# Attention of a language-model tower: how rows with vanished softmax entries are looked for

## Chip, cores and metric

The kernel runs on one core of one Trainium2 chip. The metric is the device time of one execution in microseconds. The engines are named as in the profile: PE (TensorE), ACT (ScalarE), DVE (VectorE), POOL (GpSimd), SP (SyncE, which here only issues DMAs).

## The reference, cut to what matters

An embedding and an RWKV block come first, then this attention, then a routed mixture of experts. The change lies in the attention alone. `x` is 8 sequences of 1024 tokens with 128 features; there are 8 heads of 16 features.

```python
def _attn_level(x, w_qkv, b_qkv):
    ...
    scores = jnp.einsum('bhtd,bhsd->bhts', q, k) * D ** (-0.5)
    attn = jax.nn.softmax(scores, axis=-1)
    max_ent = jnp.log(jnp.float32(T))
    entropy = jnp.mean(-jnp.sum(attn * jnp.log(attn), axis=-1) / max_ent)
    out = jnp.einsum('bhts,bhsd->bhtd', attn, v)
    ...
def _fractal(x, w_qkv, b_qkv, depth):
    out, entropy = _attn_level(x, w_qkv, b_qkv)
    if depth < MAX_DEPTH:
        gate = (entropy < ENTROPY_THRESHOLD).astype(x.dtype)
        deeper = _fractal(out, w_qkv, b_qkv, depth + 1)
        return out + gate * deeper
    return out
```

A softmax entry that is so small that it vanishes in float32 makes `attn * log(attn)` NaN, so that the gate is 0 and no deeper level counts. The kernel must therefore know, for each level, the entropy and whether any entry vanished.

## The kernel before

`stage_attention` runs a hardware loop over at most 5 levels, each under a test of the flag `active`; with the inputs of the reference two levels run. A level is 32 **slots**, one for each sequence and pair of heads: slot s works on pair p = s mod 4 of sequence s // 4. A slot is 16 **steps**; step i is one head half and one tile of 128 keys or queries. Three things are done in each step, for different slots:

- PE makes `scoreT` (keys by queries, `scores_T`) for the next step; ACT takes its exponential into `pt`, two halves of 128x512 (L1049); PE multiplies it with `v_aug` into `psV` (`products`). `v_aug` holds values, keys and a column of ones, so that `psV` also gives the softmax sum and what the entropy needs.
- PE makes `score` (queries by keys, `unit`) for the slot after next; the buffer is double, and `unit` i waits until DVE has reduced unit i-2 (`score_free`). DVE takes the row maximum (L861) and, while the flag `seek` is set, the row minimum (L860), which is what tells vanished entries. `look_for_zero` sets `seek` to 0 once a row with a vanished entry is known.
- One use of the single buffer `misc` in PSUM, from the list `uses_at`: projections (`x`, `q`, `t`), turned outputs (`o0`, `p1`), the turned maxima (`m`). PE fills it, ACT or DVE empties it.

In slots with p = 1, eight projections `t0` to `t7` (steps 8 to 15) are added, and `qa`, `qb` are at steps 3 and 5; in all others they are at steps 1 and 3. ACT takes the first bfloat16 part of the projection two steps after its use, and when both halves are there POOL makes the other two parts (`split`, L780 to L783: three operations of 64x1024), in the 29 slots that project a pair for later. The order of each engine's work is written out by hand and is that of the code: what stands behind a waiting instruction on its engine waits too. Before slot 0, `body` runs two stretches of 16 units each without any exponentials, the first with minima in every level. At the end of a level the entropy is summed and the flag set.

DVE and POOL both read and write SBUF; DVE also reads PSUM. `pair`, `unit` and `step` are used in this sense below.

Of the kernel before, what the change touches and what calls it, by code (L numbers as in the profile page):

```python
# [551 lines left out]
LN_LEAST = -87.33654475055310  # L552
# [15 lines left out]
FIRST_USES = ["x0", "x1", "q0a", "q0b", "t0", "t1", "t2", "t3", "q1a", "q1b", "t4", "t5", "t6", "t7", "q2a", "q2b", "m0"]  # L568
# [5 lines left out]
def uses_at(s, i):  # L574
# [26 lines left out]
def stage_attention(nc, io, X_tok, ACC, ident, ident_bf, parts_dram):  # L601
    with ExitStack() as ctx:
# [15 lines left out]
        rest = sb("rest", [4 * HD, SEQ])  # L618
# [94 lines left out]
        with nc.Block() as block:  # L713
# [55 lines left out]
            def _(pool):  # L769
# [68 lines left out]
            def _(dve):  # L838
                dve.memset(active[:, :], 1).then_inc(active_set, 1)
                dve.memset(mn[:, :, :], 0.0).then_inc(misc_free, BEGIN)  # L840
# [5 lines left out]
                for r in range(PAIRS):  # L846
                    last = dve.memset(v_aug[r][:, :, :, ONE_AT:ONE_AT + 1], 1.0)
# [1016 lines left out]
```

## Time and profile before

| | us |
|---|---|
| median of 3 runs | 3953.49 (3953.35 to 3955.45) |
| profiled execution, its own time | 3950.96 |
| its span | 3949.2 |
| busy: PE / DVE | 2973.8 (75%) / 2949.1 (75%) |
| busy: ACT / POOL | 1634.1 (41%) / 1056.9 (27%) |

```profile
## 2 busy tenths in 40 slices
PE   2544534688888888898886899999999999555352
DVE  6888984999999999999983766666666665388324
ACT  1422321244444454444453355555555555433110
POOL 4434322111211121122111122122122121055563
PEclk7766766699999999999997799999999999777576
```

One slice is 98.7 us. The attention fills slices 7 to 34 or so: the first level up to slice 21, the second from slice 22 on. The page gives means over both levels, so that the stretches have to be read apart.

### The profile page before, as it was taken

Reading aid. Unit: us, or ns where it says so; the run is one execution under the profiler, and the core shown is the slowest. Engines: PE = TensorE matmul, PEld = TensorE weight load, DVE = VectorE, ACT = ScalarE, POOL = GpSimd, SP = SyncE. Lnnn points to the kernel's source line nnn. Section 1 sums busy time; section 2 is a strip of 40 time slices with the busy share of each in tenths; the row PEclk is TensorE's granted clock in tenths of the full one; section 3 lists DMA queues with packets and bytes.
Section 4 is the critical chain, followed back from the end, with each engine's and each line's share of the span. In section 5 each row is a group of like instructions: output and inputs, shape, how many; then the busy total and the mean of one; then the engine's idle time right before and its main releaser. Section 6 shows DMA issues by size and latency. Waiting matters only on the chain. (4 is left out here: it accounts for less than half of the span.)

```text
span 3949.2 us, 43947 instructions
## 1 busy us (share of the span) xinstructions
PE 2973.8 (75%) x11349; PEld 980.5 (25%) x11349; DVE 2949.1 (75%) x5125; ACT 1634.1 (41%) x2787; POOL 1056.9 (27%) x932
## 2 busy tenths in 40 slices
PE   2544534688888888898886899999999999555352
PEld 1222221122222222222221222222222222233131
DVE  6888984999999999999983766666666665388324
ACT  1422321244444454444453355555555555433110
POOL 4434322111211121122111122122122121055563
PEclk7766766699999999999997799999999999777576
DMA  1400000010010011001100011110110110000235
GB/s 40 161 5 11 5 0 22 27 30 25 25 35 27 25 29 31 27 25 31 32 13 24 26 37 29 33 37 26 37 35 27 37 32 19 5 23 9 63 99 156
DMA packets 138464, 136.71 MB, mean 35 GB/s; under 512 B 40059, under 2 KB 104601, under 8 KB 138176
## 3 DMA queue, kind: packets, MB, share of 16 engines
q1 hardware_dynamic: 127936, 122.28, 11.1%
q0 software_dynamic: 10240, 11.25, 1.0%
q8 instruction: 100, 1.64, 0.2%
q14 instruction: 188, 1.54, 0.1%
HBM read 79.44 MB, written 63.05 MB: 36 GB/s over the span
## 5 line engine op out<-in xcount | busy, mean ns | idle before, releaser
L1049 ACT ACTIVATE s_pt<-s_scoreT 128x512 f32<-128x512 f32 x2048 | 1107.7, 593 | 961.7 <-PE s_scoreT L1125 776.1
L861 DVE TENSOR_REDUCE s_mx<-s_score 128x1 f32<-128x1024 f32 x1024 | 1242.8, 1218 | 317.8 <-PE s_score L1111 313.6
L1131 PE MATMUL s_psV<-s_pt,s_v_aug 128*64 128x512 f32 x4096 | 1119.8, 625 | 0.5
L1111 PE MATMUL s_score<-s_ka,s_qa 96*128 96x512 bf16 x2048 | 642.0, 396 | 156.2 <-DVE s_mx L861 135.6
L1125 PE MATMUL s_scoreT<-s_qa,s_ka 99*128 99x512 bf16 x2048 | 623.8, 386 | 68.3 <-ACT s_pt L1049 68.3
L860 DVE TENSOR_REDUCE s_mn<-s_score 128x1 f32<-128x1024 f32 x528 | 641.0, 1214 | 42.2 <-PE s_score L1111 36.8
L780 POOL TENSOR_TENSOR s_parts<-s_qk,s_parts 64x1024 bf16<-64x1024 f32 x64 | 135.8, 2121 | 1312.0 <-ACT s_parts L1035 1312.0
L1125 PEld LDWEIGHTS s_scoreT<-s_qa,s_ka 99*128 99x128 bf16 x2048 | 137.1, 98 | 731.5 <-ACT s_pt L1049 549.6
L1131 PEld LDWEIGHTS s_psV<-s_pt,s_v_aug 128*64 128x64 f32 x4096 | 203.9, 135 | 439.7 <-issue 412.7
L1111 PEld LDWEIGHTS s_score<-s_ka,s_qa 96*128 96x128 bf16 x2048 | 183.6, 99 | 487.4 <-DVE s_mx L861 282.7
L1030 ACT ACTIVATE s_qk<-s_misc,s_b_qk 64x512 f32<-64x512 f32 x128 | 87.3, 682 | 338.4 <-PE s_misc L1102 338.4
L798 POOL COPY s_v_aug<-s_qkv 128x256 f32<-128x256 f32 x64 | 25.4, 397 | 647.8 <-DVE X_tok L908 614.3
L1102 PE MATMUL s_misc<-s_xT,s_w_qk 128*64 128x512 f32 x256 | 153.8, 687 | 7.2 <-ACT s_qk L1030 3.1
L1374 POOL DMA_INDIRECT slot_x<-s_rows,s_slot_b x128 | 128.0, 1000 | 114.8 <-DVE s_slot_b L1492 75.5
L1687 POOL DMA_INDIRECT pair_y<-s_ye,s_xe x128 | 125.1, 977 | 73.7 <-issue 38.5
L433 ACT ACTIVATE s_hB<-s_psB,s_vecs 128x1024 f32<-128x1024 f32 x8 | 9.6, 1206 | 314.7 <-PE s_psB L472 314.7
L783 POOL TENSOR_TENSOR s_parts<-s_rest,s_parts 64x1024 bf16<-64x1024 f32 x64 | 135.8, 2122 | 9.7 <-issue 1.0
L1098 PE MATMUL s_misc<-s_w_tm,s_xT 128*128 128x384 f32 x256 | 130.2, 594 | 10.1 <-DVE s_qkv L894 6.8
L781 POOL TENSOR_TENSOR s_rest<-s_qk,s_parts 64x1024 f32<-64x1024 f32 x64 | 135.7, 2120 | 0.0
L1742 DVE TENSOR_TENSOR s_gT<-s_sg,s_psH 128x256 f32<-128x256 f32 x32 | 13.5, 421 | 157.2 <-ACT s_sg L1732 157.2
L894 DVE TENSOR_TENSOR s_qkv<-s_misc,s_b_tm 128x384 f32<-128x384 f32 x128 | 70.5, 550 | 73.6 <-PE s_misc L1098 73.6
L472 PE MATMUL s_psB<-ident,s_fk 128*128 128x128 f32 x64 | 15.8, 428 | 142.0 <-DVE s_fk L279 142.0
(240 smaller groups left out, 3105.0 us busy)
## 6 DMA issues: line engine op xcount, KB each, us to landing
parts_dram<-s_parts SPq DMA_DIRECT2D x64, 384.0 KB, 3.5
s_ka<-parts_dram SPq DMA_DIRECT2D x128, 96.0 KB
s_qa<-parts_dram SPq DMA_DIRECT2D x128, 96.0 KB
slot_x<-s_empty SPq DMA_DIRECT2D x16, 516.0 KB, 7.0
s_xe<-slot_x SPq DMA_DIRECT2D x32, 258.0 KB, 2.8
pair_y<-s_empty SPq DMA_DIRECT2D x16, 512.0 KB, 6.9
s_ka<-parts_dram SPq DMA_DIRECT2D x128, 64.0 KB
s_qa<-parts_dram SPq DMA_DIRECT2D x128, 64.0 KB
```

The costliest lines, as they stand in the source:

```text
L780: pool.tensor_tensor(parts[:, 1, :], qk32[:, :], parts[:, 0, :], ALU.subtract)
L781: pool.tensor_tensor(rest[:, :], qk32[:, :], parts[:, 0, :], ALU.subtract)
L783: pool.tensor_tensor(parts[:, 2, :], rest[:, :], parts[:, 1, :], ALU.subtract).then_inc(parts_ready, 1)
L860: dve.tensor_reduce(mn[:, r, i:i + 1], score[:, i % 2, :, :], AX.XY, ALU.min)
L861: dve.tensor_reduce(mx[:, r, i:i + 1], score[:, i % 2, :, :], AX.XY, ALU.max).then_inc(score_free, 1)
L1049: act.activation(pt[:, h, i % 2, :], scoreT[:, h, :], ACT.Exp, scale=SCALE).then_inc(exp_done, 1)
L1098: pe.matmul(misc[:, 0:3 * D], xT[:, bass.ts(j, P)], w_tm[:, :], start=True, stop=True).then_inc(misc_full, 1)
L1102: pe.matmul(misc[0:4 * HD, :], w_qk[:, p, :], xT[:, bass.ts(half, HALF)], start=True, stop=True).then_inc(misc_full, 1)
L1111: last = pe.matmul(score[:, i % 2, half, :], qa[r][0:KROWS, h, bass.ts(t, P)], ka[r][0:KROWS, h, bass.ts(half, HALF)], start=True, stop=True)
L1125: pe.matmul(scoreT[:, h, :], ka[p][:, h, bass.ts(t, P)], qa[p][:, h, bass.ts(th, HALF)], start=True, stop=True).then_inc(scoreT_full, 1)
L1131: last = pe.matmul(psV[h * VW:(h + 1) * VW, :], v_aug[p][:, t, h, :], pt[:, h, i % 2, :], start=(t == 0), stop=(t == TPB - 1))
L1374: pool.indirect_dma_start(out=slot_x, out_offset=bass.IndirectOffsetOnAxis(ap=slot_b[:, k, j:j + 1], axis=0), in_=rows[k][:, j, :], in_off ...
```

## The change

The minimum over the scores is dropped at all times. In its place stands a certificate. DVE reduces each unit to 32 group maxima of 32 keys each (`mg`), still one instruction over 1024 elements, and `join_groups` makes the row maximum of them behind step 15, and the gaps between group maxima and row maximum. ACT takes the exponential of the gaps (step 2 of the next slot), POOL the squares of queries and keys (`squares`, ahead of its other work of the slot). `bound_lows`, behind step 5, bounds the softmax sum by the 32 gaps and compares the room left above the smallest normal number with the product of the norms of query and key; PE turns the four columns of `cert` (use `c`, step 9) and `judge_lows` sets `fail`. Only if the certificate fails for a pair and no vanished entry has been found (`found`) does the general path run in the next slot: DVE keeps a running minimum over the exponentials `pt` (`lowest`) and folds it with `find_zeros` after steps 7 and 15; ACT then waits for `pt_read` before it writes `pt` anew. Without it `pt_read` is raised by 16 at once. The test of `seek` moves two steps ahead of the slot's end: steps 14 and 15 of a slot are issued by DVE behind the test of the next one, in the same order as before.

```diff
-V_AT, ONE_AT, K_AT = 0, HD, 2 * HD
-
-LN_ZERO = LN_LEAST - 1.0
+V_AT, K_AT, ONE_AT, ONES = 0, HD, 2 * HD, 2 * HD
+LEAST = 2.0 ** -126
+GROUPS = 32
+NEAR, FAR = 2.0, 16.0
+LN_ROOM = 126 * math.log(2.0) - 0.1 - math.log(SEQ / GROUPS) - (math.log(FAR) - 1.0)
+NEAR_LESS = math.log(FAR) - math.log(NEAR)
+NORM_SLACK = 1.002
+LEAD = 2
 BEGIN = 1
...
+    if s < SLOTS - 1 and i == 9:
+        uses += ["c"]
...
         pool.tensor_tensor(parts[:, 1, :], qk32[:, :], parts[:, 0, :], ALU.subtract)
-        pool.tensor_tensor(rest[:, :], qk32[:, :], parts[:, 0, :], ALU.subtract)
         pool.drain()
-        pool.tensor_tensor(parts[:, 2, :], rest[:, :], parts[:, 1, :], ALU.subtract).then_inc(parts_ready, 1)
+        pool.tensor_tensor(qk32[:, :], qk32[:, :], parts[:, 0, :], ALU.subtract)
+        pool.drain()
+        pool.tensor_tensor(parts[:, 2, :], qk32[:, :], parts[:, 1, :], ALU.subtract).then_inc(parts_ready, 1)
         pool.drain()
...
+    def squares(r, count):
+        pool.drain()
+        wait_apart(pool, sq_free, count + BEGIN, preset)
+        keys = v_aug[r][:, :, :, K_AT:K_AT + HD]
+        pool.tensor_tensor(sq[:, 0, :, :, :], q_tm[r][:, :, :, :], q_tm[r][:, :, :, :], ALU.mult)
+        pool.tensor_tensor(sq[:, 1, :, :, :], keys, keys, ALU.mult).then_inc(sq_ready, 1)
+
     def slot(s, level):
         b, p = divmod(s, PAIRS)
         last = b == BATCH - 1
+        if with_max(s):
+            squares((p + 1) % PAIRS, level * SLOTS + s + 1)
...
+        squares(0, level * SLOTS)
...
-    def reduce_unit(r, i, count, with_min):
+    def reduce_unit(r, i, count):

         dve.wait_ge(score_full, count)
-        if with_min:
-            dve.tensor_reduce(mn[:, r, i:i + 1], score[:, i % 2, :, :], AX.XY, ALU.min)
-        dve.tensor_reduce(mx[:, r, i:i + 1], score[:, i % 2, :, :], AX.XY, ALU.max).then_inc(score_free, 1)
-
-    def look_for_zero(r):
-
-
-        dve.tensor_tensor(span[0:1, :], mn[0:1, r, :], mx[0:1, r, :], ALU.subtract)
-        dve.drain()
-        dve.tensor_scalar(span[0:1, :], span[0:1, :], SCALE, LN_ZERO, ALU.mult, ALU.is_ge)
-        dve.drain()
-        dve.tensor_reduce(seek[:, :], span[0:1, :], AX.X, ALU.min)
-        dve.drain()
+        dve.tensor_reduce(mg[:, i, :], score[:, i % 2, :, :].rearrange("p b n -> p (b n)").rearrange("p (g n) -> p g n", g=GROUPS),
+                          AX.X, ALU.max).then_inc(score_free, 1)
+
+    def join_groups(r):
+
+        dve.drain()
+        dve.tensor_reduce(mx[:, r, :], mg[:, :, :], AX.X, ALU.max)
+        dve.drain()
+        dve.tensor_tensor(gap[:, :, :], mg[:, :, :],
+                          mx[:, r, :].rearrange("p (n o) -> p n o", o=1).broadcast_to([P, 2 * TPB, GROUPS]),
+                          ALU.subtract).then_inc(gap_ready, 1)
+        dve.drain()
+
+    def bound_lows(r, number):
+
+
+        dve.wait_ge(sq_ready, number + 1)
+        dve.tensor_reduce(norms[:, :, :, :], sq[:, :, :, :, :], AX.X, ALU.add).then_inc(sq_free, 1)
+        dve.wait_ge(gap_done, number + 1)
+        dve.tensor_reduce(zb[:, :], gap[:, :, :], AX.X, ALU.add)
+        dve.tensor_scalar(room[:, :, :].rearrange("p h t -> p (h t)"), mx[:, r, :], -SCALE, LN_ROOM, ALU.mult, ALU.add)
+        dve.drain()
+        dve.tensor_scalar(zn[:, :], zb[:, :], 1.0 / NEAR, -NEAR_LESS, ALU.mult, ALU.add)
+        dve.drain()
+        dve.scalar_tensor_tensor(out=zb[:, :], in0=zb[:, :], scalar=1.0 / FAR, in1=zn[:, :], op0=ALU.mult, op1=ALU.min)
+        dve.drain()
+        dve.tensor_tensor(room[:, :, :].rearrange("p h t -> p (h t)"), room[:, :, :].rearrange("p h t -> p (h t)"), zb[:, :],
+                          ALU.subtract)
+        dve.drain()
+        dve.tensor_scalar(rq[:, :, :], norms[:, 0, :, :].rearrange("p t h -> p h t"), 1e-30, None, ALU.add)
+        dve.tensor_reduce(cert[:, 0:2], norms[:, 1, :, :].rearrange("p t h -> p h t"), AX.X, ALU.max)
+        dve.drain()
+        dve.reciprocal(rq[:, :, :], rq[:, :, :])
+        dve.scalar_tensor_tensor(out=room[:, :, :], in0=room[:, :, :], scalar=0.0, in1=room[:, :, :],
+                                 op0=ALU.max, op1=ALU.mult)
+        dve.drain()
+        dve.tensor_tensor(room[:, :, :], room[:, :, :], rq[:, :, :], ALU.mult)
+        dve.drain()
+        dve.tensor_reduce(cert[:, 2:4], room[:, :, :], AX.X, ALU.min, negate=True).then_inc(cert_ready, 1)
+
+    def judge_lows(count):
+
+        dve.wait_ge(misc_full, count)
+        dve.tensor_reduce(worst[:, :], misc[0:1, :].rearrange("p (k n) -> p k n", k=4), AX.X, ALU.max).then_inc(misc_free, 1)
+        dve.drain()
+        dve.scalar_tensor_tensor(out=fails[:, :], in0=worst[:, 0:2], scalar=SCALE * SCALE * NORM_SLACK, in1=worst[:, 2:4],
+                                 op0=ALU.mult, op1=ALU.add)
+        dve.drain()
+        dve.tensor_reduce(fail[:, :], fails[:, :], AX.X, ALU.max)
+        dve.drain()
+        dve.tensor_scalar(fail[:, :], fail[:, :], 0.0, None, ALU.is_gt)
+        dve.drain()
+
+    def choose_seek():
+
+        dve.tensor_tensor(seek[:, :], fail[:, :], found[:, :], ALU.is_gt)
+        dve.drain()
+
+    def lowest(i, count):
+        dve.wait_ge(exp_done, count * 2 + BEGIN)
+        tile = pt[:, :, i % 2, :]
+        if i % TPB == 0:
+            dve.tensor_copy(low[:, :, :], tile).then_inc(pt_read, 1)
+        elif i % TPB < TPB - 1:
+            dve.tensor_tensor(low[:, :, :], low[:, :, :], tile, ALU.min).then_inc(pt_read, 1)
+        else:
+            dve.tensor_tensor(low[:, :, :], low[:, :, :], tile, ALU.min)
+            dve.drain()
+            dve.wait_ge(pv_done, count + BEGIN)
+            find_zeros(tile)
...
+    def find_zeros(spare):
+        for h in range(2):
+            near, far = slice(64 * h, 64 * (h + 1)), slice(64 * (1 - h), 64 * (2 - h))
+            first, at = slice(64 * h, 64 * h + 32), slice(64 * h + 32, 64 * h + 64)
+            dve.tensor_copy(spare[near, 0, :], low[far, h, :])
...
+            dve.scalar_tensor_tensor(out=spare[at, 0, :], in0=psV[at, :], scalar=LEAST, in1=spare[at, 0, :],
+                                     op0=ALU.mult, op1=ALU.is_gt)
...
+        dve.memset(tick[:, :], 0.0).then_inc(pt_read, 1)
...
+        if with_unit(s):
+            reduce_unit((p + 2) % PAIRS, i, (g + 2) * STEPS + i + 1)
+            if i == STEPS - 1:
+                join_groups((p + 2) % PAIRS)
...
+            elif name == "c":
+                judge_lows(count)
+                choose_seek()
...
+        if i == 0 and with_max(s):
+
+            split_max((p + 1) % PAIRS, s + 1)
+        if i == 5 and with_max(s):
+            bound_lows((p + 1) % PAIRS, g + 1)
+    def share(s, level, with_min):
+        if not with_min:
+            dve.memset(tick[:, :], 0.0).then_inc(pt_read, STEPS)
+        if s > 0:
+            for i in range(STEPS - LEAD, STEPS):
+                step(s - 1, i, level)
         for i in range(STEPS):
+            if with_min:
+                lowest(i, g * STEPS + i + 1)
+            if i < STEPS - LEAD or s == SLOTS - 1:
+                step(s, i, level)
         if s == SLOTS - 1:
+            half_done(s % PAIRS, 1, s // PAIRS, use(level, s, "o1") + 1)
+        if with_min:
+            choose_seek()
+        with dve.If(dve.value_load(seek[0:1, 0:1], min_val=0, max_val=1) > 0):
+            share(s, level, True)
+        with dve.Else():
+            share(s, level, False)
...
+        join_groups(0)
         split_max(0, 0)
-        look_for_zero(0)
         copy_max(first_use(level, "m0") + 1)
+        bound_lows(0, level * SLOTS)
         base = level * (SLOTS * STEPS) + STEPS
-        with dve.If(dve.value_load(seek[0:1, 0:1], min_val=0, max_val=1) > 0):
-            for i in range(STEPS):
-                reduce_unit(1, i, base + i + 1, True)
-        with dve.Else():
-            for i in range(STEPS):
-                reduce_unit(1, i, base + i + 1, False)
+        for i in range(STEPS):
+            reduce_unit(1, i, base + i + 1)
+            if i == 1:
+                judge_lows(first_use(level, "c0") + 1)
+                choose_seek()
+        join_groups(1)
...
         dve.wait_ge(ln_done, level + 1)
-        dve.tensor_tensor(all_min[:, :, :], all_min[:, :, :], all_max[:, :, :], ALU.subtract)
-        dve.tensor_tensor(all_dot[:, :, :], all_max[:, :, :], all_dot[:, :, :], ALU.subtract)
-        dve.drain()
         dve.scalar_tensor_tensor(out=all_dot[:, :, :], in0=all_dot[:, :, :], scalar=SCALE,
                                  in1=all_z[:, :, :], op0=ALU.mult, op1=ALU.add)
-        dve.scalar_tensor_tensor(out=all_min[:, :, :], in0=all_min[:, :, :], scalar=SCALE,
-                                 in1=all_z[:, :, :], op0=ALU.mult, op1=ALU.subtract)
-        dve.drain()
-        dve.tensor_scalar(all_min[:, :, :], all_min[:, :, :], LN_LEAST, None, ALU.is_lt)
-        dve.tensor_reduce(sums[:, 0:1], all_dot[:, :, :], AX.XY, ALU.add)
-        dve.drain()
-        dve.tensor_reduce(sums[:, 1:2], all_min[:, :, :], AX.XY, ALU.add).then_inc(sums_ready, 1)
+        dve.drain()
+        dve.tensor_copy(sums[:, 1:2], seen[:, :])
+        dve.tensor_reduce(sums[:, 0:1], all_dot[:, :, :], AX.XY, ALU.add).then_inc(sums_ready, 1)
...
+    def raise_gaps(count):
+
+        act.wait_ge(gap_ready, count)
+        act.activation(gap[:, :, :], gap[:, :, :], ACT.Exp, scale=SCALE).then_inc(gap_done, 1)
...
             act.wait_ge(pv_done, g * STEPS + max(i - 1, 0) + BEGIN)
+            act.wait_ge(pt_read, g * STEPS + max(i - 1, 0) + BEGIN)
...
+            if i == 2 and with_max(s):
+                raise_gaps(g + 2)
...
+    def turn_cert(count, ready):
+        pe.wait_ge(cert_ready, ready)
+        pe.wait_ge(misc_free, count + BEGIN)
+        for k in range(4):
+            last = pe.transpose(misc[0:1, bass.ts(k, P)], cert[:, k:k + 1], ident[:, :])
+        last.then_inc(misc_full, 1)
```

## Rows read from the trace of the kernel before

**Rows 1.** Page, part 5: groups of instructions; count | busy us, mean ns | idle before.
```profile
L861 DVE TENSOR_REDUCE s_mx<-s_score 128x1 f32<-128x1024 f32 x1024 | 1242.8, 1218 | 317.8 <-PE s_score L1111 313.6
L860 DVE TENSOR_REDUCE s_mn<-s_score 128x1 f32<-128x1024 f32 x528 | 641.0, 1214 | 42.2 <-PE s_score L1111 36.8
```

**Rows 2.** Busy us (instructions) in windows: PE, PEld, DVE, ACT, POOL; clock, DMA, GB/s.
```profile
2332.81:2368.74 35.93, 34.66 (x144) 9.82 (x142) 23.07 (x37) 20.54 (x38) 8.02 (x7) 1.00 0.13 34
2404.28:2447.20 42.92, 41.84 (x168) 13.80 (x167) 27.55 (x46) 21.59 (x40) 8.03 (x7) 1.00 0.11 29
760.34:2060.20 1299.86, 1148.20 (x4401) 306.61 (x4401) 1241.05 (x1735) 624.56 (x1153) 241.35 (x207) 0.97 0.10 28
2216.24:3339.13 1122.89, 1085.29 (x4404) 317.88 (x4404) 723.50 (x1166) 624.26 (x1153) 241.22 (x207) 1.00 0.12 32
```

**Rows 3.** Timeline (start us, us), second level, a slot with p = 2.
```profile
2640.81 0.60 PE L1111 MATMUL s_score<-s_ka,s_qa 96*128 96x512 bf16 x2
2641.45 1.23 DVE L861 TENSOR_REDUCE s_mx<-s_score 128x1 f32<-128x1024 f32 x1 [0.76 <-PE s_score L1111]
...
2646.80 0.60 PE L1111 MATMUL s_score<-s_ka,s_qa 96*128 96x512 bf16 x2
...
2649.31 1.08 PE L1131 MATMUL s_psV<-s_pt,s_v_aug 128*64 128x512 f32 x4
...
2651.29 1.08 PE L1131 MATMUL s_psV<-s_pt,s_v_aug 128*64 128x512 f32 x4
...
2653.75 1.08 PE L1131 MATMUL s_psV<-s_pt,s_v_aug 128*64 128x512 f32 x4
```

**Rows 4.** Timeline of POOL in the same slot.
```profile
2640.99 2.12 POOL L780 TENSOR_TENSOR s_parts<-s_qk,s_parts 64x1024 bf16<-64x1024 f32 x1 [28.33 <-ACT s_parts L1035]
2643.08 2.12 POOL L781 TENSOR_TENSOR s_rest<-s_qk,s_parts 64x1024 f32<-64x1024 f32 x1
2645.34 2.12 POOL L783 TENSOR_TENSOR s_parts<-s_rest,s_parts 64x1024 bf16<-64x1024 f32 x1
2647.74 0.72 POOL L790 TENSOR_TENSOR ACC<-ACC,X_tok 128x256 f32<-128x256 f32 x1 [0.28 <-issue]
```

**Rows 5.** Timeline, three places where DVE and POOL both work on SBUF.
```profile
79.05 2.33 POOL L236 TENSOR_TENSOR ACC<-ACC 128x1024 f32<-128x1024 f32 x1
79.65 1.76 DVE L275 TENSOR_SCALAR s_veps<-s_mv 128x8 f32<-128x8 f32 x1
...
189.13 3.35 POOL L230 TENSOR_TENSOR s_xr<-s_e,s_vs 128x1024 f32<-128x1024 f32 x1
190.35 3.21 DVE L329 TENSOR_TENSOR s_xk<-s_xk,s_e 128x1024 f32<-128x1024 f32 x1
...
2018.56 0.73 POOL L790 TENSOR_TENSOR ACC<-ACC,X_tok 128x256 f32<-128x256 f32 x1 [23.62 <-DVE X_tok L908]
2018.68 0.63 DVE L915 TENSOR_TENSOR s_dots<-s_dots,s_rz 128x8 f32<-128x8 f32 x1
```

**Rows 6.** Timeline: two DVE operations on 16 elements with a drain between.
```profile
2632.65 0.17 DVE L876 TENSOR_SCALAR s_mparts<-s_mx 128x16 bf16<-128x16 f32 x1
2632.90 0.18 DVE L878 SCALAR_TENSOR_TENSOR s_mrest<-s_mx,s_mparts 128x16 f32<-128x16 f32 x1
```

**Rows 7.** Groups of DVE instructions, 640 to 3400 us.
```profile
L911 DVE TENSOR_REDUCE s_dots<-s_prod 128x8 f32<-128x128 f32 x128 | 35.5, 278 | 0.2
L995 DVE SCALAR_TENSOR_TENSOR s_all_dot<-s_all_dot,s_all_z 128x512 f32<-128x512 f32 x2 | 1.4, 692 | 0.1
```

**Rows 8.** Timeline, PE behind its longest wait in the first level's slots.
```profile
2024.47 0.60 PE L1111 MATMUL s_score<-s_ka,s_qa 96*128 96x512 bf16 x2 [3.59 <-DVE s_mx L861]
...
2028.28 1.37 PE L1131 MATMUL s_psV<-s_pt,s_v_aug 128*64 128x512 f32 x4
```

**Rows 9.** Timeline: end of the first level's sums; the second level's second stretch of units.
```profile
2113.34 0.69 DVE L992 TENSOR_TENSOR s_all_min<-s_all_min,s_all_max 128x512 f32<-128x512 f32 x1 [0.70 <-ACT s_all_z L1081]
...
2117.18 0.69 DVE L1003 TENSOR_REDUCE s_sums<-s_all_min 128x1 f32<-128x512 f32 x1
...
2193.80 18.83 DVE L861 TENSOR_REDUCE s_mx<-s_score 128x1 f32<-128x1024 f32 x16 [0.74 <-PE s_score L1111]
```

More of the change, by code:

```diff
@@ L1 @@
+import math
 from contextlib import ExitStack
@@ L625, in stage_attention @@
         oT = sb("oT", [P, 2, HALF])
+        mg = sb("mg", [P, 2 * TPB, GROUPS])
+        gap = sb("gap", [P, 2 * TPB, GROUPS])
+        zb = sb("zb", [P, 2 * TPB])
+        zn = sb("zn", [P, 2 * TPB])
         mx = sb("mx", [P, PAIRS, 2 * TPB])
-        mn = sb("mn", [P, PAIRS, 2 * TPB])
+        sq = sb("sq", [P, 2, TPB, 2, HD])
+        norms = sb("norms", [P, 2, TPB, 2])
+        room = sb("room", [P, 2, TPB])
+        rq = sb("rq", [P, 2, TPB])
+        cert = sb("cert", [P, 4])
+        worst = sb("worst", [1, 4])
+        fails = sb("fails", [1, 2])
+        fail = sb("fail", [1, 1])
+        found = sb("found", [1, 1])
+        seen = sb("seen", [P, 1])
+        seen_now = sb("seen_now", [P, 2])
+        low = sb("low", [P, 2, HALF])
+        tick = sb("tick", [1, 1])
         mrest = sb("mrest", [P, 2 * TPB])
@@ L829, in body @@
                             wait_apart(pool, misc_free, first_use(level, "t7") + 1 + BEGIN, preset)
-                            values(0)
-                            values(1)
+                            for v in range(2):
+                                values(v)
                         split(level * SLOTS + r + 1)
+                    squares(0, level * SLOTS)
                     each_slot(level, slot)
@@ L839, in _ @@
                 dve.memset(active[:, :], 1).then_inc(active_set, 1)
-                dve.memset(mn[:, :, :], 0.0).then_inc(misc_free, BEGIN)
+                dve.memset(found[:, :], 0.0).then_inc(misc_free, BEGIN)
+                dve.memset(seen[:, :], 0.0).then_inc(pt_read, BEGIN)
+                dve.memset(fail[:, :], 0.0).then_inc(sq_free, BEGIN)
                 for r in range(PAIRS):
@@ new lines, in find_zeros @@
+                def find_zeros(spare):
[4 more added lines that the diff above has]
+                        dve.drain()
+                        dve.tensor_tensor(low[near, h, :], low[near, h, :], spare[near, 0, :], ALU.min)
+                        dve.drain()
+                        dve.tensor_copy(spare[at, 0, :], low[first, h, :])
+                        dve.drain()
+                        dve.tensor_tensor(spare[at, 0, :], low[at, h, :], spare[at, 0, :], ALU.min)
+                        dve.drain()
+                        dve.scalar_tensor_tensor(out=spare[at, 0, :], in0=psV[at, :], scalar=LEAST, in1=spare[at, 0, :],
+                                                 op0=ALU.mult, op1=ALU.is_gt)
+                        dve.drain()
+                        dve.tensor_reduce(seen_now[at, 0:1], spare[at, 0, :], AX.X, ALU.max)
+                        dve.drain()
+                        dve.tensor_tensor(seen[at, :], seen[at, :], seen_now[at, 0:1], ALU.max)
+                        dve.drain()
+                    for h in range(2):
+                        dve.tensor_copy(worst[0:1, 0:1], seen[64 * h + 32:64 * h + 33, :])
+                        dve.drain()
+                        dve.tensor_tensor(found[:, :], found[:, :], worst[0:1, 0:1], ALU.max)
+                        dve.drain()
+                    dve.memset(tick[:, :], 0.0).then_inc(pt_read, 1)
@@ L922, in half_done, with step @@
                                         zs[:, :, :].rearrange("p h t -> p (h t)"))
-                        dve.tensor_copy(all_dot[:, bass.ds(b * PAIRS + p, 1), :].rearrange("p o n -> p (o n)"),
-                                        dots[:, :, :].rearrange("p h t -> p (h t)"))
+                        dve.tensor_tensor(all_dot[:, b * PAIRS + p, :], mx[:, p, :], dots[:, :, :].rearrange("p h t -> p (h t)"), ALU.subtract)
                         dve.drain()
-                def steps(s, level, with_min):
+                def step(s, i, level):
@@ L1078, in body @@
                             first_part(half)
+                    raise_gaps(level * SLOTS + 1)
                     each_slot(level, slot)
```

68 lines of the change are left out of this document (29 added, 39 removed).

## Prediction, made before the changed kernel ran

> **What bounds the kernel now.** I read the page first: maxima and minima alone are 1884 us of DVE, and there are 1024 maxima but 528 minima [rows 1]. 528 is 512 + 16: the first level takes a minimum in each of its 512 units, the second only in the 16 units of its first pair. So the two levels are read apart, by windows from the first `split_max` of the slots to that of slot 30, 30 slots each [rows 2]. The reader is to see that the first takes 1299.9 us with DVE busy 1241 (95%), the second 1122.9 with PE busy 1085 (97%) and DVE 723. The first level is set by DVE, the second by PE, and what dropping the minima can give in the slots is the difference, 177.0 us, not the 641 us of the minima: behind DVE stands PE at once.
>
> How a slot of the second level runs decides the rest. In a slot with p = 2 unit 5 starts on PE at 2640.81, its maximum runs from 2641.45 for 1.23 us, and unit 8 starts at 2646.80, 5.99 us behind unit 5 [rows 3]. An ordinary step is 1.98 us of PE (the products start at 2649.31 and 2651.29), one with four turned tiles 2.46 (2651.29 to 2653.75) [rows 3]. Unit 8 needs the maximum of unit 6. Whatever DVE does between the maxima of 5 and 6 is covered by 5.99 less the end of maximum 5 (1.87) less maximum 6 (1.2): 2.9 us of cover, and all that is longer stalls PE, on the path.
>
> **The change part by part.** All is summed against the profiled execution's own time, 3950.96 us, 0.06% under the median of 3953.49.
>
> *Minima in slots*, taken away: -177.0 (above). Bound: if the first level's stalls were all due to them; the second level, which has none, shows it.
>
> *Minima in the two stretches ahead of slot 0*: three stretches lose 16 minima of 1.13 to 1.21 us each, 54 us at most. The second stretch of the first level is nothing but DVE (16 maxima alone take 18.83 us [rows 9], so the minima were another 16 to 19). The first stretches carry four projections and two `q` projections on PE and are followed by `join_groups`, `split_max`, and the new `bound_lows`, which waits for POOL's squares behind its third `split`. I take 16 + 2 + 2 = -20, bounds -10 and -50.
>
> *End of a level*: from 2113.34 to the end of the last sum at 2117.87 are 4.5 us [rows 9]; two operations of 0.69 and a copy stay. -3 for each level, -6.
>
> *Group maxima*: the same 1024 elements with 32 results in place of one. No row has 32 results; the nearest is 8 results from 128 elements, 278 ns, against 692 ns for 512 elements [rows 7]: 414 ns for 384 elements, 1.08 ns each, which leaves 140 ns for the 128-element one to begin with, as for any. Eight results cost nothing to be seen; I take 0 and bound it by 0.05 us, covered by DVE's idle third in the second level. The leading two steps and the moved test of `seek` leave the order as it was: 0. `join_groups` (two operations of 512, 1.5 us) falls where PE waits at the slot's border: 0. ACT's exponential of 512 gaps falls into its idle time in step 2 (ACT is busy 20.5 of 35.9 us [rows 2]): 0.
>
> *Use `c`*: four turned columns of `cert` with the identity as moving operand. The nearest row is four turned tiles, 2.46 - 1.98 = 0.48 us of PE [rows 3]. On the path in every slot.
>
> *`bound_lows`* is the term that decides. Without anyone in the way: two reductions over 512 elements at 0.69 [rows 7] and eight stages on 16 elements 0.25 apart (2632.65, 2632.90 [rows 6]) are 3.4 us against 2.9 of cover, a stall of 0.5. But POOL is not away. In the slots with p = 0, 2 and 3 its `split` starts 0.18 us behind unit 5 and holds three operations of 2.12 us, then one of 0.72 (2640.99 to 2648.46) [rows 4], and behind these come now the two of `squares`. Three places show what DVE does then [rows 5]: an operation on 8 elements with one SBUF operand takes 1.76 us, to 81.41, where POOL's ends at 81.38; one on two SBUF operands 0.63, to 2019.31, where POOL's ends at 2019.29; and one of 1024 elements 3.21, which is POOL's remaining 2.13 and then its own. DVE is held until POOL's instruction ends, and POOL's next one until DVE's is through. (The Trainium skill, SBUF — State Buffer, section Who interferes with whom, says the same more sharply: whoever issues first has the shared pair of ports for the whole instruction, the other blocks fully; copies and operations with a scalar take the pair as well as those with two SBUF inputs, reductions never. The three places agree; no run so far shows 16 elements beside a 64x1024 operation.) Seven of the small operations of `bound_lows` are of these kinds. In time behind unit 5: the reductions end at 3.1; the first small one waits for `split`'s second, to 4.6; the second slips into the drain between; the third waits for `split`'s third, to 6.9; the fifth waits for `add_output`, to 7.8; the last two wait for the squares, to 9.2 or 9.6. Maximum 6 then ends at 10.2 to 11.0 and unit 8 starts there and not at 5.99: a stall of 4.2 to 5.0, I take 4.6. Bounds: 3.5 if DVE is free as soon as `split` is done, 5.8 if each of the seven waits.
>
> *The clock* follows. Behind a wait of 3.59 us PE ran at the lower of its two levels: from 2024.47 to 2028.28 it did what takes 2.5 us at the higher, and products took 1.37 instead of 1.08 [rows 3, 8], a loss of some 1.6 us with what follows. For a wait of 4.6 us I take 1.9, bounds 0 and 2.3.
>
> So a slot with p = 0, 2 or 3 and a `split` costs 0.48 + 4.6 + 1.9 = 7.0 us more (4.0 to 8.6). There are 22 in a level; slot 0 of the second level is counted apart: 43 x 7.0 = +301 (172 to 370).
>
> *Slots with p = 1*: `qb` is at step 5, `split` starts some 5 us behind unit 5, when `bound_lows` is through. There `t1` shares step 9 with `c` and waits until DVE has reduced 512 elements of `misc`, 0.69 and the semaphores. 0.48 + 0.87 = 1.35, for 14 slots +19 (7 to 40). The four late slots without `split`: +2.
>
> *The general path.* Worked out from the reference's own inputs by the formula of the diff in float32: in the first level all 32 pairs pass, the closest (slot 9) at 0.99 of its room; in the second all fail, with hundreds of thousands of vanished entries in the first pair. So only slot 0 of the second level runs it. DVE then has 16 passes of 1024 over `pt` (1.2 each, twice the 0.69 less one start), 14 maxima, about 18 us of `find_zeros` and 8 of the rest: 62, with waits on POOL 68, against 35.9 [rows 2]. +32, bounds +20 and +55.
>
> Sum: -177 - 20 - 6 + 301 + 19 + 2 + 32 = +151. 3950.96 + 151 = 4102, and with the 2.5 us to the median 4104.
>
> **The rivals.**
>
> *DVE is not held.* If operations of 16 elements slip past POOL's, `bound_lows` stalls PE for 0.5 and the clock stays: 43 x 0.98 = 42 in place of 301, and 27 for the general path: 3840, faster by 2.9%. For it: all held operations in the trace stand beside operations on 128 partitions, `split` is on 64, and no DVE operation of the kind stands beside a `split`. Against it: in three of three places, of two kinds of DVE operation, 8 elements were enough. The point from which it decides is 3.5 us for each of the 43 slots; under that the change is faster.
>
> *The clock stays up.* All as forecast, but PE isn't lowered: 43 x 1.9 = 82 less, 4022.
>
> *DVE gets several operations between two of POOL's.* The stall is 3.5 or less; with the lower clock's 1.6 at most and the larger gain ahead of slot 0, 3950 to 4020.
>
> *The certificate doesn't do what it says.* If it fails on the chip in the first level, each of 30 slots pays 25 us more than a contended one: 4850. Slot 9 alone: 25 more.
>
> (The Trainium skill, TensorE: Matmul & The Clock Gate, section HAM oscillation, tells that waits of PE which recur in each turn of a loop make each burst begin at the low clock. By it the second of these rivals is out and the 1.9 us stand; rows 8 show one such wait only.)
>
> **How the numbers follow.** Forecast as summed, with the clock's loss: 0.60. Clock stays: 0.15. Several operations: 0.06, of which 0.02 within 0.2%. Not held: 0.15. Certificate: 0.02. Clock and stall otherwise: 0.02. The likeliest case's own range is 3975 to 4190 (43 x 4.0 to 43 x 8.6, and the other terms' ends in part). The range of 8 in 10 leaves out only the not-held case and the failed certificate, and goes down to 3935 for the gain ahead of slot 0: 3935 to 4190. 0.2% is 8 us, about what a measurement of this kernel tells from no change; faster by more 0.17, within 0.03, slower 0.80.
>
> **What would show it.** In the windows of 30 slots: both levels near 1285 us, with PE's clock under 1 in the second level too; if not held, both near 1155. The small operations of `bound_lows` with means of 0.5 to 1 us and maxima near 2.1; if not held, 0.17. PE's wait on DVE for `score` some 4 to 5 us in 43 slots, none in the slots with p = 1. `lowest` 16 times, `find_zeros` twice. 32 results: the maximum still 1.22 us. Minima gone, and the second stretch ahead of slot 0 shorter by 16 us in the first level. The forecast is wrong if POOL's `split` no longer starts beside unit 5, or if DVE's operations pass it.

## The result and the profile after

The kernel after takes 4135.5 us (median of 4 runs, 4134.7 to 4137.5), the kernel before 3953.4 (4 runs, 3951.9 to 3955.5): a ratio of 1.046, 95% interval 1.0443 to 1.0479. The forecast was 4104 with the range 3935 to 4190 and 0.80 for slower. The profiled execution took 4134.7, 183.8 more than that of before, where the sum gave 151.

From the page of the kernel after, its parts 1 and 5:

```profile
PE 3045.9 (74%) x11605; PEld 1023.1 (25%) x11605; DVE 2911.4 (70%) x5701; ACT 1667.2 (40%) x2851; POOL 1134.9 (27%) x1060
...
L897 DVE TENSOR_REDUCE s_mg<-s_score 128x32 f32<-128x1024 f32 x1024 | 1232.3, 1221 | 367.5 <-PE s_score L1260 332.8
...
L1260 PE MATMUL s_score<-s_ka,s_qa 96*128 96x512 bf16 x2048 | 662.5, 407 | 229.8 <-DVE s_mg L897 216.8
```

The minima are gone, and 32 results in place of one cost nothing: 1221 ns against 1218 [rows 1]. PE waits longer for DVE's maxima, 217 us in all. Before it was 136 us, by this row of the page of before:

```profile
L1111 PE MATMUL s_score<-s_ka,s_qa 96*128 96x512 bf16 x2048 | 642.0, 396 | 156.2 <-DVE s_mx L861 135.6
```

In the slots of the second level these waits of more than 0.3 us came to 0.9 us before the change and come to 101 us after it.

The same 30 slots of each level as in [rows 2], by windows, with slot 0 of the second level apart (us; busy time of PE, PEld, DVE, ACT and POOL; then PE's granted clock, the DMA share and GB/s):

```profile
740.07:2039.43 1299.36, 1149.12 (x4513) 330.47 (x4514) 963.91 (x1705) 639.19 (x1182) 277.86 (x267) 0.95 0.10 28
2185.56:2263.14 77.58, 42.72 (x149) 11.20 (x149) 64.10 (x109) 22.42 (x42) 8.61 (x5) 0.76 0.06 16
2263.14:3523.84 1260.70, 1116.46 (x4373) 321.33 (x4375) 932.73 (x1651) 618.02 (x1143) 270.32 (x262) 0.95 0.10 28
```

In the first level DVE fell from 1241 to 964 us busy and the time stayed at 1299: everything gained is given back inside the slots. In the second, which had nothing to gain, 1122.9 became 1338.3. No engine is full any more; what sets the time is a wait that recurs.

A slot is called contended here when POOL's `split` runs beside `bound_lows`: p = 0, 2 or 3, with a `split`. One of them (slot 4 of the second level, p = 0; its unit 5 starts at 2403.21) on DVE, in order of time:

```profile
2403.85 1.22 DVE L897 TENSOR_REDUCE s_mg<-s_score 128x32 f32<-128x1024 f32 x1 [0.76 <-PE s_score L1260]
2404.99 0.67 DVE L914 TENSOR_REDUCE s_norms<-s_sq 128x32 f32<-128x512 f32 x1
2405.58 0.68 DVE L916 TENSOR_REDUCE s_zb<-s_gap 128x16 f32<-128x512 f32 x1
2406.17 1.64 DVE L917 TENSOR_SCALAR s_room<-s_mx 128x16 f32<-128x16 f32 x1
2407.89 0.18 DVE L919 TENSOR_SCALAR s_zn<-s_zb 128x16 f32<-128x16 f32 x1
2408.14 1.95 DVE L921 SCALAR_TENSOR_TENSOR s_zb<-s_zb,s_zn 128x16 f32<-128x16 f32 x1
2410.16 0.18 DVE L923 TENSOR_TENSOR s_room<-s_room,s_zb 128x16 f32<-128x16 f32 x1
2410.41 0.61 DVE L926 TENSOR_SCALAR s_rq<-s_norms 128x16 f32<-128x16 f32 x1
...
2411.16 0.25 DVE L929 RECIPROCAL s_rq<-s_rq 128x16 f32<-128x16 f32 x1
2411.33 0.50 DVE L930 SCALAR_TENSOR_TENSOR s_room<-s_room 128x16 f32<-128x16 f32 x1
2411.91 0.49 DVE L933 TENSOR_TENSOR s_room<-s_room,s_rq 128x16 f32<-128x16 f32 x1
...
2412.59 2.36 DVE L897 TENSOR_REDUCE s_mg<-s_score 128x32 f32<-128x1024 f32 x2
```

POOL in the same stretch:

```profile
2403.39 2.12 POOL L805 TENSOR_TENSOR s_parts<-s_qk,s_parts 64x1024 bf16<-64x1024 f32 x1 [5.68 <-ACT s_parts L1174]
2405.65 2.12 POOL L807 TENSOR_TENSOR s_qk<-s_qk,s_parts 64x1024 f32<-64x1024 f32 x1
2407.92 2.13 POOL L809 TENSOR_TENSOR s_parts<-s_qk,s_parts 64x1024 bf16<-64x1024 f32 x1
2410.27 0.72 POOL L816 TENSOR_TENSOR ACC<-ACC,X_tok 128x256 f32<-128x256 f32 x1 [0.22 <-issue]
2411.19 0.61 POOL L832 TENSOR_TENSOR s_sq<-s_q_tm 128x256 f32<-128x256 f32 x1 [0.20 <-issue]
2411.76 0.61 POOL L833 TENSOR_TENSOR s_sq<-s_v_aug 128x256 f32<-128x256 f32 x1
```

Five operations of 16 elements take 0.49 to 1.95 us, and each of them ends within 0.05 us of one of POOL's ends (the first two 2407.81 and 2407.77, 2410.09 and 2410.05). They are held: they have begun, and end only when POOL's operation does. (The Trainium skill, SBUF — State Buffer, section Who interferes with whom, has POOL and DVE share one pair of ports, held for the whole instruction; the trace agrees, also in what is left alone: the reductions, and the reciprocal with its one operand, which ran 0.25 us beside the squares.) PE from unit 7 to the use `c`:

```profile
2407.17 0.60 PE L1260 MATMUL s_score<-s_ka,s_qa 96*128 96x512 bf16 x2
...
2408.76 0.61 PE L1281 MATMUL s_scoreT<-s_qa,s_ka 99*128 99x512 bf16 x2
2413.87 1.03 PE L1260 MATMUL s_score<-s_ka,s_qa 96*128 96x512 bf16 x2 [4.51 <-DVE s_mg L897]
2414.84 1.98 PE L1287 MATMUL s_psV<-s_pt,s_v_aug 128*64 128x512 f32 x4
...
2418.56 1.92 PE L1287 MATMUL s_psV<-s_pt,s_v_aug 128*64 128x512 f32 x4
2420.42 0.60 PE L1274 MATMUL s_misc<-ident,s_cert 128*1 128x128 f32 x4
```

Unit 8 starts 10.66 us behind unit 5, in place of 5.99 [rows 3], and its matmuls take nearly twice their time until 2420.42. Windows before and behind the wait (the third number from the end is PE's clock):

```profile
2405.19:2409.37 4.18, 4.18 (x18) 1.02 (x16) 4.03 (x5) 2.70 (x6) 3.90 (x3) 1.00 0.00 0
2413.87:2420.42 6.55, 6.55 (x15) 1.16 (x16) 3.56 (x4) 1.08 (x2) 0.00 (x0) 0.51 0.28 60
```

The same wait stands in all 43 slots that the prediction counted, 3.9 to 4.95 us, mean 4.53. From unit 8 to `c` takes 5.0 to 6.6 us there, mean 5.83; at the higher clock the same work takes 3.52 us (in the run with the filled wait below).

A slot with p = 1 (from 2613.73) shows four more waits; DVE, then PE:

```profile
2626.80 2.14 DVE L933 TENSOR_TENSOR s_room<-s_room,s_rq 128x16 f32<-128x16 f32 x1
...
2652.63 0.06 DVE L1091 MEMSET s_tick<- 1x1 f32 x1 [2.89 <-issue]
```

```profile
2630.41 0.60 PE L1260 MATMUL s_score<-s_ka,s_qa 96*128 96x512 bf16 x2 [1.62 <-DVE s_mg L897]
...
2636.05 0.91 PE L1247 MATMUL s_misc<-s_w_tm,s_xT 128*128 128x384 f32 x2 [0.77 <-DVE s_worst L940]
...
2654.48 0.91 PE L1247 MATMUL s_misc<-s_w_tm,s_xT 128*128 128x384 f32 x2 [0.73 <-DVE s_qkv L1019]
...
2657.88 0.66 PE L1295 MATMUL s_misc<-ident,s_oT 128*128 128x128 f32 x4 [0.62 <-DVE s_qkv L1019]
```

Here the last small operation meets the beginning of the `split` (1.62 us of PE, in 2 of the 14 slots), and `t1` waits behind `c` (0.77, in all 14). DVE stands idle for 2.89 us at the test of `seek` between steps 13 and 14, which delays `t6`, and behind it `t7` (0.73) and `p1` (0.62).

### The profile page after: what moved, and what is told of

It reads as the page before. It is cut to its first block and busy times, and to the rows that moved or that the text cites. A ratio compares the mean times of both kernels' runs of the same rounds, so it can differ in the third digit from the quotient of the medians.

```text
span 4133.0 us, 47616 instructions
## 1 busy us (share of the span) xinstructions
PE 3045.9 (74%) x11605; PEld 1023.1 (25%) x11605; DVE 2911.4 (70%) x5701; ACT 1667.2 (40%) x2851; POOL 1134.9 (27%) x1060
## 5 line engine op out<-in xcount | busy, mean ns | idle before, releaser
L897 DVE TENSOR_REDUCE s_mg<-s_score 128x32 f32<-128x1024 f32 x1024 | 1232.3, 1221 | 367.5 <-PE s_score L1260 332.8
L1287 PE MATMUL s_psV<-s_pt,s_v_aug 128*64 128x512 f32 x4096 | 1162.2, 647 | 10.2 <-ACT s_oT L1179 9.7
L1260 PE MATMUL s_score<-s_ka,s_qa 96*128 96x512 bf16 x2048 | 662.5, 407 | 229.8 <-DVE s_mg L897 216.8
L1281 PE MATMUL s_scoreT<-s_qa,s_ka 99*128 99x512 bf16 x2048 | 637.2, 394 | 83.6 <-ACT s_pt L1195 83.6
L805 POOL TENSOR_TENSOR s_parts<-s_qk,s_parts 64x1024 bf16<-64x1024 f32 x64 | 136.1, 2127 | 1355.2 <-ACT s_parts L1174 1355.2
L1260 PEld LDWEIGHTS s_score<-s_ka,s_qa 96*128 96x128 bf16 x2048 | 198.5, 101 | 532.1 <-DVE s_mg L897 281.2
L1251 PE MATMUL s_misc<-s_xT,s_w_qk 128*64 128x512 f32 x256 | 140.3, 631 | 5.8 <-ACT s_qk L1169 3.1
L807 POOL TENSOR_TENSOR s_qk<-s_qk,s_parts 64x1024 f32<-64x1024 f32 x64 | 136.6, 2134 | 9.1 <-issue 0.2
L809 POOL TENSOR_TENSOR s_parts<-s_qk,s_parts 64x1024 bf16<-64x1024 f32 x64 | 136.0, 2124 | 9.7 <-issue 0.9
L200 POOL TENSOR_TENSOR s_rs<-s_veps,s_exponent 128x8 f32<-128x8 f32 x24 | 40.2, 1675 | 243.0 <-DVE s_veps L276 243.0
```

Of the source, the lines that this page charges most:

```text
L805: pool.tensor_tensor(parts[:, 1, :], qk32[:, :], parts[:, 0, :], ALU.subtract)
L807: pool.tensor_tensor(qk32[:, :], qk32[:, :], parts[:, 0, :], ALU.subtract)
L809: pool.tensor_tensor(parts[:, 2, :], qk32[:, :], parts[:, 1, :], ALU.subtract).then_inc(parts_ready, 1)
L897: dve.tensor_reduce(mg[:, i, :], score[:, i % 2, :, :].rearrange("p b n -> p (b n)").rearrange("p (g n) -> p g n", g=GROUPS), AX.X, ALU.ma ...
L1251: pe.matmul(misc[0:4 * HD, :], w_qk[:, p, :], xT[:, bass.ts(half, HALF)], start=True, stop=True).then_inc(misc_full, 1)
L1260: last = pe.matmul(score[:, i % 2, half, :], qa[r][0:KROWS, h, bass.ts(t, P)], ka[r][0:KROWS, h, bass.ts(half, HALF)], start=True, stop=True)
```

## The experiments

All times are medians of 4 runs or more; the kernel before took 3950.3 to 3952.2 beside them.

**bound_lows three steps earlier**

```diff
-                    if i == 5 and with_max(s):
+                    if i == 2 and with_max(s):
                         bound_lows((p + 1) % PAIRS, g + 1)
...
-                        if i == 2 and with_max(s):
+                        if i == 1 and with_max(s):
                             raise_gaps(g + 2)
```

> bound_lows behind the maximum of unit 2 instead of unit 5, the exponential of the gaps behind step 1 instead of step 2; nothing else is changed. At that place POOL is idle in every slot of the kernel after. Theory (DVE's small operations are held by POOL's split, and the clock falls behind the wait): the 43 waits of PE of 4.5 us and what the lower clock adds behind each (2.2 us) go, 0.3 us each stay for a late maximum of unit 3, and the waits of 1.6 us in slots with p = 1 go: 4135 - 43 x 6.6 - 14 x 1.2 = 3835 us; no operation of bound_lows over 0.4 us but the two long reductions of 0.68. Rival (it is the number and length of its operations with their drains, wherever they stand): a PE wait of about 4 us behind step 2, 4100 us or more.

Measured: 3846.9 us, 0.974 of before (0.9723 to 0.9756). The two operations that had been held longest, by their line (minimum, median and maximum of 64, in ns):

```profile
L917 DVE TENSOR_SCALAR s_room<-s_mx x64: 163/165/276, 710.3 to 3240.5; 128x16 f32<-128x16 f32 x64
...
L921 DVE SCALAR_TENSOR_TENSOR s_zb<-s_zb,s_zn x64: 174/176/177, 711.2 to 3241.0; 128x16 f32<-128x16 f32 x64
```

Before the move their medians were 1637 and 1943 ns. The contended slots of the second level fell from 43.2 to 36.5 us, 0.7 above before (35.7), of which 0.42 are `c`: its step takes 2.40 us of PE in place of 1.98. The number of operations and drains is the same, so that rival is out. The 12 us over the theory are for the greater part the slots with p = 1, which kept their length (45.2 in place of 45.5).

**bound_lows left in place, POOL's split moved behind it**

```diff
                     if with_proj(s):
+                        pool.wait_ge(cert_ready, level * SLOTS + s + 2)
                         split(level * SLOTS + s + 4)
```

> POOL's split of each slot waits until bound_lows of the same slot is through; bound_lows stays behind unit 5. The same operations in the same places on DVE, only POOL's are elsewhere. Theory (held by POOL): bound_lows takes its own 3.4 us, PE waits 0.5 us and the clock stays up: 4135 - 43 x 6.4 - 14 x 1.2 = 3843 us, 3830 to 3870 since split and what hangs on it start some 4 us later. Rival (own length on DVE): 4135 us as before. Rival (the late split delays qa and ka two slots on): waits of PE on the DMA, 3900 or more.

Measured: 3853.1 us, 0.975 (0.9736 to 0.9769). DVE's program is that of after to the instruction; only POOL's place has changed, and 282 us are gone. The first small operation (one line further down in this kernel):

```profile
L918 DVE TENSOR_SCALAR s_room<-s_mx x64: 162/165/278, 710.1 to 3245.0; 128x16 f32<-128x16 f32 x64
```

With the run above, the collision itself is shown as the cause, and not the place of `bound_lows` among the steps. The late `split` cost little (four slots of 37.5, one of 38.1 and one of 39.2 where the rest take 36 to 37).

**PE kept busy while it waits**

```diff
+                        if i == 8 and p != 1 and with_proj(s):
+                            for _ in range(6):
+                                pe.matmul(misc[64:128, 0:3 * D], ident[:, 0:64], w_tm[:, :], start=True, stop=True)
                         if with_unit(s):
```

> Kernel after with six products of 384 columns on PE that nobody reads, ahead of unit 8 in the slots with p other than 1 that have a split: PE works while it waits for the maximum of unit 6. DVE and POOL do what they did, the wait for unit 8 stays where it is. Theory (the lower clock comes from PE's waiting, and costs 2.2 us behind each of the 43 waits): 4135 - 43 x 2.2 = 4040 us, 4030 to 4065 if the six products reach past the maximum by up to 0.5 us; PE's granted clock 1.00 in the slots. Rival (the lower clock is not due to the wait, or costs nothing since DVE is late anyway): 4135 us or more.

Measured: 4039.0 us, 96.5 less than after, 2.2 for each of the 43 waits. The window over the slots of the first level has PE's clock at 1.00 where after had 0.95:

```profile
740.00:2000.00 1260.00, 1198.37 (x4816) 361.25 (x4815) 968.45 (x1723) 645.97 (x1194) 278.29 (x267) 1.00 0.10 29
```

The same place of the same slot, from unit 8 to `c`:

```profile
2361.41 0.60 PE L1260 MATMUL s_score<-s_ka,s_qa 96*128 96x512 bf16 x2 [0.51 <-DVE s_mg L897]
...
2364.93 0.60 PE L1274 MATMUL s_misc<-ident,s_cert 128*1 128x128 f32 x4
```

These are 3.52 us, where the slot of after above took 6.55. So of the 289 us that the first experiment won back, a third was clock. PE's wait for the maximum is not shortened by work that nobody reads; the work behind it is.

**The kernel before without minima**

```diff
-                    if with_min:
-                        dve.tensor_reduce(mn[:, r, i:i + 1], score[:, i % 2, :, :], AX.XY, ALU.min)
```

> Kernel before without any of its 528 minima, nothing else: it leaves out the minima, so the count of vanished probabilities rests on the maxima alone. This is what the change could give at most by dropping them. The prediction's terms: 3953 - 177 in the slots - 20 ahead of slot 0 = 3756 us. From the trace of after, which lost 11.5 us in the first of the stretches ahead of slot 0 where the prediction took 2: 3953 - 177 - 18 - 12 - 15 = 3731 us. Rival (with the minima gone something other than PE sets the first level): over 3780 us.

The kernel leaves out the minima. Measured: 3746.0 us, 0.948 (0.9466 to 0.9498). The 30 slots of both levels:

```profile
731.85:1865.87 1134.02, 1087.60 (x4404) 316.42 (x4404) 739.86 (x1256) 624.27 (x1153) 241.38 (x207) 1.00 0.11 32
2008.76:3132.90 1124.14, 1086.50 (x4404) 317.85 (x4404) 723.15 (x1165) 624.29 (x1153) 241.27 (x207) 1.00 0.11 32
```

PE is at once the bound, as forecast. The slots give 1299.9 - 1134.0 = 165.9, not 177.0, since the first level keeps 10 us over the second. Outside the slots of both levels 40 us are gained, where the prediction took 26 together with the end of a level: the first stretches are shorter by 14 and 15 us.

**The use c moved off t1**

```diff
-    if s < SLOTS - 1 and i == 9:
+    if s < SLOTS - 1 and i == (4 if p == 1 else 9):
         uses += ["c"]
```

On top of the first experiment.

> e1_step2 with the use c in slots with p = 1 at step 4 instead of step 9, where it shares the step with t1; elsewhere it stays at 9. Theory (in these slots PE waits 0.77 us until DVE has reduced the turned columns out of the one bank): the 0.77 us go in 15 slots, 3847 - 12 = 3835 us. Rival (the 1.6 us of DVE that c takes at step 4 come on top of bound_lows at step 2 and delay a maximum): no gain, 3847 to 3860.

Measured: 3831.3 us, 0.970 (0.9683 to 0.9718), 15.6 less than without: slots with p = 1 take 44.2 in place of 45.2. This is the best kernel of the study that computes all that the change computes.

**Lead of zero, lead of one**

```diff
-LEAD = 2
+LEAD = 0
```

`LEAD` is the number of steps by which the test of `seek` stands ahead of the slot's end. Both runs start from the kernel of 3831.3 us.

> e2_c4 with a lead of 0 in place of 2: the test of seek stands between two slots again, as before the change. Theory (DVE stands idle 2 to 3 us at the test, wherever it is; between steps 13 and 14 it delays t6 and t7 in slots with p = 1, PE waits 0.75 and 0.6 us; between two slots PE's wait of 1.27 us hides it): 15 x 1.0 less, 3835 - 15 = 3820 us. Rival (at the border it delays the first maximum and p1 in every slot): 3835 or more, up to 62 x 0.5 more.

Measured: 3951.6 us (10 runs), 120 us more than with a lead of two; the rival holds, and it costs about four times the 0.5 us for each slot that it was given at most. Who waits for DVE's `tick` behind the test, from the list of waits (total, times, longest in us), and the same place on PE's timeline:

```profile
ACT s_pt L1195 <- DVE s_tick L1091: 104.9, 44, 4.1
```

```profile
2423.17 1.07 PE L1251 MATMUL s_misc<-s_xT,s_w_qk 128*64 128x512 f32 x2 [1.64 <-DVE X_tok L1033]
```

With the test between two slots, DVE is idle 3.1 us on average behind `join_groups` (197 us in 63), ACT's exponential of step 2 waits for `tick`, and PE waits until DVE has finished `p1` and freed `misc`: 1.64 us in the slot shown, and there are some 50 such waits. A contended slot takes 38.8 us in place of 36.4.

> e2_c4 with a lead of 1 in place of 2: the test of seek stands between steps 14 and 15. Lead 0 took 3951.6 us, since p1 and ACT's exponentials of step 2 waited for DVE behind the test. Theory (one step of 2 us covers the 1.6 us that PE waited for p1): as lead 2 in the ordinary slots, and t7 alone is delayed in slots with p = 1: 3820 to 3835 us. Rival (join_groups, which now stands between the test and the slot's first maximum, makes DVE late for p1): some 0.5 to 1 us in each slot, 3860 to 3890 us.

Measured: 3869.1 us, 37.8 more than with two: again the rival's time, but not in each slot. 24 us of it lie in the 14 slots behind those with p = 1 (38.9 us in place of 37.2 from PE's first product of one slot to that of the next). There PE waits 1.94 to 2.19 us for `misc` in ten of them, where it was 0.6, as `join_groups` and `t7` stand between the test and `p1`. The rest was not followed.

**No general path**

```diff
-                    dve.tensor_tensor(seek[:, :], fail[:, :], found[:, :], ALU.is_gt)
+                    dve.tensor_scalar(seek[:, :], fail[:, :], 2.0, None, ALU.is_gt)
...
-                    dve.tensor_copy(sums[:, 1:2], seen[:, :])
+                    dve.tensor_copy(sums[0:1, 1:2], fail[:, :])
```

> Kernel after with seek always 0, so that no slot goes the general path; the certificate is worked out as in after, and whether the second level has vanished entries is told by the failed certificate instead of the count: the kernel leaves out that search. Theory (the general path runs in slot 0 of the second level only and costs 77.6 - 43.4 = 34 us there, as a slot with p = 0 takes 43.4): 4135 - 34 = 4101 us. Rival (the slot's length hides a wait for something else, a DMA or code being loaded, that stays): 4115 or more.

`seek` is always 0 here, and the failed certificate stands for the count: the kernel leaves out the search. Measured: 4099.0 us, 36.5 less than after. Slot 0 of the second level takes 41.4 us in place of 77.6, which is all of it.

**No test either**

```diff
-                    with dve.If(dve.value_load(seek[0:1, 0:1], min_val=0, max_val=1) > 0):
-                        share(s, level, True)
-                    with dve.Else():
-                        share(s, level, False)
+                    share(s, level, False)
```

With the edit above, on the kernel of 3831.3 us.

> e2_c4 (with its lead of two) with seek always 0 and no test of it: DVE's program holds the ordinary slot alone, without branch and general path; the count of vanished entries is left out and replaced by the failed certificate. Theory (the test is paid for only where something hangs on DVE in step 14, that is in slots with p = 1, some 0.8 us each, and in the first slot; the general path costs what it did in the kernel after): 3831 - 75.4 + 36.5 - 15 x 0.8 = 3780 us. Rival (DVE's idle time at the test is hidden in every slot): 3792 us. Rival (the branch costs PE in all 62 slots): 3770 us or less.

Measured: 3777.0 us. 54.3 are gone; the first slot of the second level accounts for 75.9 - 38.4 = 37.5, and the 14 slots with p = 1 for some 14, 1 us each (43.3 in place of 44.2). The other 3 were not followed. In these 14 slots a certified pair is not free of the search: it pays for the branch that could lead there.

**POOL's operations cut in two**

```diff
-                    pool.tensor_tensor(parts[:, 1, :], qk32[:, :], parts[:, 0, :], ALU.subtract)
+                    for c in (a, b):
+                        pool.tensor_tensor(parts[:, 1, c], qk32[:, c], parts[:, 0, c], ALU.subtract)
```

and so for the other two; `a` and `b` are the halves of 512 columns.

> Kernel after with each of the three operations of POOL's split cut into two of 512 columns. Theory (DVE gets in one small operation for each operation of POOL, and is held until that one ends): holds are half as long but there are twice as many, the seven small operations end beside the squares as before, PE's wait stays 4.5 us: 4135 us, 4110 to 4150. Rival (each small operation is held at most once by the operation under way and slips through at its end, so what counts is the length of POOL's instruction): the two holds of 1.6 and 1.9 us become 0.8 each, the wait of PE falls to 2.5 us and the lower clock with it in part: 4135 - 43 x 2 to 4 = 3965 to 4050 us.

Measured: 4091.4 us, 44 less than after, between the two. PE's wait is 3.8 us in place of 4.5. DVE in one contended slot:

```profile
2385.16 0.82 DVE L922 TENSOR_SCALAR s_room<-s_mx 128x16 f32<-128x16 f32 x1
2386.05 1.04 DVE L924 TENSOR_SCALAR s_zn<-s_zb 128x16 f32<-128x16 f32 x1
2387.16 0.18 DVE L926 SCALAR_TENSOR_TENSOR s_zb<-s_zb,s_zn 128x16 f32<-128x16 f32 x1
2387.41 0.98 DVE L928 TENSOR_TENSOR s_room<-s_room,s_zb 128x16 f32<-128x16 f32 x1
2388.47 1.03 DVE L931 TENSOR_SCALAR s_rq<-s_norms 128x16 f32<-128x16 f32 x1
```

Each hold is about half as long, and beside the `split` there are four where there were two: DVE still gets in about one operation for each of POOL's. What it wins is at the end, where the last operation (2390.52) no longer waits for the second of the squares, which starts at 2391.19.

## Why the prediction was right

**The term that decides** was right in its mechanism and its size. Behind unit 5 the first, the third and the fifth small operation were to end at 4.6, 6.9 and 7.8, the last at 9.2 or 9.6; in the slot shown they end at 4.60, 6.88, 7.81 and 9.19. Unit 8 was to start at 10.2 to 11.0 and starts at 10.66, a stall of 4.67 where 4.6 was taken. The clock's part was given 1.9 with bounds 0 and 2.3; the filled wait measures 2.2, so this term was mis-sized by 0.3, and single slots lose up to 6.6 - 3.52 = 3.1, over its upper bound. `c` was given 0.48 and takes 0.42. Together with `c` a contended slot of the second level is 7.44 us longer (43.17 against 35.73), forecast 7.0. (The Trainium skill, TensorE: Matmul & The Clock Gate, section HAM oscillation, has recurring waits of PE start each burst at the low clock; the trace agrees, in all 43 slots.)

**The sum against the trace**, in us of the profiled executions; the measured minima in slots are those of the kernel before without them, the contended and p = 1 slots of the first level are counted against that kernel:

| term | forecast | measured |
| --- | --- | --- |
| minima in slots | -177 | -166 |
| ahead of slot 0, end of levels | -26 | -31 |
| 43 contended slots | +301 | +303 |
| 14 slots with p = 1 | +19 | +37 |
| general path, slot 0 of the second level | +32 | +39 |
| slots without `split` | +2 | +1 |
| sum | +151 | +183 |

The sum is 32 us short, within the range. More than half of that is the slots with p = 1, and a third the minima.

**Minima in slots**: the step "the second level, which has none, shows it" missed 11 us. Without minima the first level still takes 10 us more than the second.

**Ahead of slot 0**: 5 us off in the sum, and wrong in its parts. The prediction put the gain into the second stretch of the first level (16) and gave the first stretches 2 each. The first ones won 11.5 in the first level and, with the shorter end of the level, 15.4 in the second, since DVE had been their bound too. The second stretch won 8.8 in one level and lost 5.5 in the other (all by the starts of `split_max`): `bound_lows`, `c` and `join_groups` stand in it, and in the first level DVE idles 3.6 us at the test of `seek`.

**Slots with p = 1**: mis-sized, +2.6 us each in place of 1.35. The wait of `t1` was forecast at 0.87 and is 0.77. The statement that `split` starts when `bound_lows` is through fails in 2 of the 14, where the last operation is held for 2.14 us. The larger part is another step: "the leading two steps and the moved test of `seek` leave the order as it was: 0" failed. The test leaves DVE idle for 2.2 us on average (138 us in 63 tests), which is hidden where DVE has slack, and not where a `t` stands in every step: without the test these slots are 1.0 us shorter. Nor is the lead without effect: it is what keeps the test off the path elsewhere, as the leads of 1 and 0 show with 38 and 120 us.

**General path**: 39.5 us over the slot of before in place of 32, within its bounds. The certificate held in all of the first level and `lowest` ran in one slot, as worked out.

**The rivals** are all out. "DVE is not held" (3840) is what the kernels with the collision removed measure, 3847 and 3853, so its price was right and its premise wrong. "The clock stays up" (4022) is the kernel with the filled wait, 4039. "Several operations between two of POOL's" is out, since each of POOL's operations let one in, with a second only where POOL drains (2407.89 and 2410.16). The certificate did what it says.

## What to carry to other kernels

Before small VectorE operations are put into a step, look at what GpSimd does in that step. Beside GpSimd operations of 2.1 us, two VectorE operations that take 0.17 us alone took 1.64 and 1.95 here, and the cover that was reckoned for their own length was gone. Moving the block to a step in which GpSimd is idle was worth 7% here, a third of it TensorE's clock. Together with one shared bank avoided it turned a loss of 4.6% into a gain of 3.0%. The branch on a run-time value left VectorE idle for 2.2 us on average and up to 4.3 here: put such a branch where the others have two steps in hand, and don't count a rare path as free because it isn't taken.

## What was not expected of the hardware

The idle time of DVE at a test of a register is 2.2 us on average and up to 4.3, and 1 us of it shows in each slot in which every step hangs on DVE. What makes the test so long was not tried. And cutting the other engine's operations into halves gives back only 0.7 of the 4.5 us of PE's wait, as the number of holds beside the `split` doubles.
